# Row groups of 14, 13, 13 in a masked adjacency product, a third buffer for the negatives, and a finish split between ScalarE and GpSimd

**Profiler page.** The page is one execution under the profiler, slowest core; times in us unless marked ns, Lnnn a source line. Parts: engine busy times, 40 slices in busy tenths (PEclk is TensorE's granted clock), DMA queues, the critical chain, the costliest instruction groups (busy, mean ns, idle before and its releaser), DMA issues.

```text
span 290.4 us, 10372 instructions
## 1 busy us (share of the span) xinstructions
PE 244.6 (84%) x4736; PEld 234.9 (81%) x4736; DVE 257.4 (89%) x248; ACT 206.8 (71%) x185; POOL 206.6 (71%) x99
## 2 busy tenths in 40 slices
PE   2407978699999999799993999989897989999980
PEld 0007978699999999789993999989796989999980
DVE  0999999999999999999984999989897999999913
ACT  3586889999586588876664686767699636878830
POOL 7039578858899999945889299976745267676730
PEclk9999989599999999979998699999998999999995
DMA  7999999999999999999999999999989899999402
GB/s 202 423 402 409 417 418 416 422 374 329 421 419 415 417 420 418 415 420 417 419 421 421 416 419 419 417 418 418 414 326 366 282 392 419 413 409 408 193 2 91
DMA packets 18060, 109.30 MB, mean 376 GB/s; under 512 B 1392, under 2 KB 1472, under 8 KB 18000
## 3 DMA queue, kind: packets, MB, share of 16 engines
q1 hardware_dynamic: 17216, 105.90, 90.5%
q10 hardware_dynamic: 752, 2.66, 2.3%
q0 software_dynamic: 48, 0.08, 0.1%
HBM read 105.89 MB, written 2.62 MB: 374 GB/s over the span
## 4 chain that ended last, share of the span: by engine, by line
PE 35%; DVE 28%; DMA 19%; POOL 9%; issue 8%; SPq 0%; DVEq 0%; POOLq 0%
DMA a_ring<-adj_t 17%; DVE m_ring L530 16%; PE ps L393 14%; PE ps L395 13%; POOL neg L271 6%; PE ps L415 6%; DVE out_sb L556 3%; DVE stats L491 3%; POOL x_sb L258 2%; DMA x_sb<-x 2%; DVE out_sb L478 1%; POOL h_full L256 1%; DVE ps L515 1%; PE ps L405 1%; DVE rem_m L522 1%
## 5 line engine op out<-in xcount | busy, mean ns | idle before, releaser
L530 DVE SCALAR_TENSOR_TENSOR m_ring<-ps,label_col,a_ring 128x1920 bf16<-128x1920 uint8 (+1 forms) x117 | 221.1, 1946 | 12.8 <-DMA a_ring<-adj_t 11.0
L393 PE MATMUL ps<-h_sb,m_ring 128*128 128x129 f16 x1560 | 199.3, 225 | 30.4 <-DVE m_ring L530 12.9
L337 ACT ACTIVATE junk<-a_ring 128x3840 uint8<-128x3840 uint16 (+3 forms) x60 | 174.5, 2908 | 61.4 <-DMA a_ring<-adj_t 56.6
L271 POOL TENSOR_SCALAR neg<-a_ring 128x3840 bf16<-128x3840 f32 (+1 forms) x57 | 168.6, 2966 | 58.7 <-PE ps L415 58.7
L395 PE MATMUL ps<-h_sb,m_ring 128*128 128x128 f16 x1560 | 199.2, 227 | 0.0
L393 PEld LDWEIGHTS ps<-h_sb,m_ring 128*128 128x128 bf16 x1560 | 156.6, 101 | 35.1 <-issue 20.4
L395 PEld LDWEIGHTS ps<-h_sb,m_ring 128*128 128x128 bf16 x1560 | 155.3, 100 | 1.3 <-issue 1.1
L415 PE MATMUL ps<-h_sb,neg 128*128 128x1 f16 x1520 | 46.4, 163 | 0.6 <-issue 0.4
L415 PEld LDWEIGHTS ps<-h_sb,neg 128*128 128x128 bf16 x1520 | 44.2, 96 | 0.9 <-issue 0.8
L321 ACT ACTIVATE h_full<-x_sb,shift,rstd 128x128 f32<-128x128 f32 x40 | 15.8, 479 | 3.3 <-issue 2.1
L248 POOL CAST h_sb<-h_full 128x1280 f16<-128x1280 f32 x4 | 5.0, 1260 | 13.1 <-ACT h_full L321 13.1
(11 more groups left out here) (57 smaller groups left out, 49.5 us busy)
## 6 DMA issues: line engine op xcount, KB each, us to landing
a_ring<-adj_t SPq DMA_DIRECT2D x38, 1920.0 KB, 15.3
a_ring<-adj_t SPq DMA_DIRECT2D x19, 1160.0 KB, 8.4
x_sb<-x SPq DMA_DIRECT2D x4, 640.0 KB, 16.2
h_full<-h ACTq DMA_DIRECT2D x4, 640.0 KB, 9.1
a_ring<-adj_t SPq DMA_DIRECT2D x2, 960.0 KB, 13.3
result<-out_sb SPq DMA_DIRECT2D x2, 960.0 KB, 14.9
result<-out_sb SPq DMA_DIRECT2D x1, 640.0 KB, 3.3
a_ring<-adj_t SPq DMA_DIRECT2D x1, 580.0 KB, 6.2
```

Source lines behind the costliest of these rows:

```text
L271: nc.gpsimd.tensor_scalar(neg[:, n % 2, 0:nb, 0:w], a_ring[:, q % SLOTS, 0:nb, 0:w], 0.0, -BIG, ALU.min, ALU.max).then_inc(neg_made, 1)
L337: nc.scalar.activation(junk[k % 2][:, 0:nb * w].rearrange("p (b i) -> p b i", i=w), a_u16[:, q % SLOTS, 0:nb, 0:2 * w:2], ACT.Copy, accum_ ...
L393: nc.tensor.matmul(acc(k, 0, W1), m, h_sb[:, b, 0:W1], start=(b == 0 and k % PER_BANK == 0), stop=False, skip_group_check=True)
L530: nc.vector.scalar_tensor_tensor(m_ring[:, at % MR, 0:WIDTH[g]], label_row[g], label_col[:, b:b + 1], a_ring[:, q % SLOTS, b % 2, 0:WIDTH[ ...
```

**Timings so far.**

- time, median of 3 runs: 291.27 us (289.29 to 291.39)
- profiled execution: 292.26 us, span 290.4 us
- busy share of the span: TensorE 84%, VectorE 89%, ScalarE 71%, GpSimd 71%
- mean granted TensorE clock: 0.947 of full
- DMA: 109.30 MB, mean 376 GB/s
- chain that ended last: TensorE 35%, VectorE 28%, DMA 19%, GpSimd 9%, no wait shown 8%

**Reference program.**

```python
# x: 5000 x 128, adj: 5000 x 5000 of zeros and ones, h0: 5000 x 128, y: 5000 x 16 one-hot, all f32
h = relu(layernorm(x))
m = adj * (y @ y.T)                      # keeps the edges between equal labels
m = m / maximum(sum(abs(m), axis=1), 1e-12)
out = x + 0.9 * (m @ h) + 0.1 * h0
```

**Change tried.** The groups become 14, 13 and 13 tiles. The `neg` tile gets three buffers, and TensorE folds a chunk's negatives in right after the blocks of the same chunk. The remainder of 8 source nodes enters the sums of groups 1 and 2 at chunk 3, no longer at chunk 17. For groups 0 and 1 the finish leaves VectorE: ScalarE, after its low-bit sum of the next group's chunk 0, reads each tile's accumulator out of PSUM with the reciprocal as scale, and GpSimd, after the negatives of the next group's chunk 2, adds the base to the whole group in one instruction, for which the store then waits. Group 2 is finished as before.

```diff
--- before.py
+++ after.py
@@ -18,7 +18,7 @@
 
 
     PER_BANK = 3
-    GROUP = [15, 15, 10]
+    GROUP = [14, 13, 13]
     NG = len(GROUP)
     FIRST = [sum(GROUP[:g]) for g in range(NG)]
     WIDTH = [min(N, (FIRST[g] + GROUP[g]) * P) - FIRST[g] * P for g in range(NG)]
@@ -32,6 +32,7 @@
     CHUNKS = (NB + 1) // 2
     SLOTS = 5
     MR = 6
+    NEGS = 3
     PART = 10
     RELU_AT = (-1, 3, 5, 9)
     STAGES = [slice(0, PART), slice(PART, B)]
@@ -76,7 +77,7 @@
 
         a_ring = sb("a_ring", [P, SLOTS, 2, GW], F32)
         m_ring = sb("m_ring", [P, MR, GW], BF16)
-        neg = sb("neg", [P, 2, 2, GW], BF16)
+        neg = sb("neg", [P, NEGS, 2, GW], BF16)
         junk = [sb(f"junk{n}", [P, 2 * GW], U8) for n in range(2)]
         x_sb = sb("x_sb", [P, B, F], F32)
         h_full = sb("h_full", [P, 2, PART, F], F32)
@@ -136,7 +137,7 @@
         relu_ready, h_ready, base_ready = sem("relu_ready"), sem("h_ready"), sem("base_ready")
         rem_masked, masked = sem("rem_masked"), sem("masked")
         neg_made, neg_used = sem("neg_made"), sem("neg_used")
-        checked, m_used, rows_ready = sem("checked"), sem("m_used"), sem("rows_ready")
+        checked, m_used, rows_ready, out_ready = sem("checked"), sem("m_used"), sem("rows_ready"), sem("out_ready")
         sums_closed = sem("sums_closed")
         out_stored = sem("out_stored")
         dve_step, bad_cleared = sem("dve_step"), sem("bad_cleared")
@@ -183,7 +184,10 @@
             sp.dma_start(y_sb[:, :, :], y[:, :, :]).then_inc(y_loaded, 16)
 
             def store_group(g):
-                sp.wait_ge(rows_ready, FIRST[g] + GROUP[g])
+                if g < NG - 1:
+                    sp.wait_ge(out_ready, g + 1)
+                else:
+                    sp.wait_ge(rows_ready, FIRST[g] + GROUP[g])
                 sp.dma_start(out[:, FIRST[g]:FIRST[g] + GROUP[g], :], out_sb[:, 0:GROUP[g], :]).then_inc(out_stored, 16)
 
             for g, c in every:
@@ -266,10 +270,17 @@
                 q = place[g, c]
                 n, nb, w = signs_by(q), len(blocks_of(c)), WIDTH[g]
                 pool.wait_ge(a_loaded[q % SLOTS], 16 * (q // SLOTS + 1))
-                if n >= 2:
-                    pool.wait_ge(neg_used, n - 1)
-                nc.gpsimd.tensor_scalar(neg[:, n % 2, 0:nb, 0:w], a_ring[:, q % SLOTS, 0:nb, 0:w], 0.0, -BIG,
+                if n >= NEGS:
+                    pool.wait_ge(neg_used, n - NEGS + 1)
+                nc.gpsimd.tensor_scalar(neg[:, n % NEGS, 0:nb, 0:w], a_ring[:, q % SLOTS, 0:nb, 0:w], 0.0, -BIG,
                                         ALU.min, ALU.max).then_inc(neg_made, 1)
+
+            def add_base(g):
+                nb = GROUP[g]
+                pool.wait_ge(rows_ready, FIRST[g] + nb)
+                pool.wait_ge(base_ready, -(-(FIRST[g] + nb) // PART))
+                nc.gpsimd.tensor_tensor(out_sb[:, 0:nb, :], out_sb[:, 0:nb, :], x_sb[:, FIRST[g]:FIRST[g] + nb, :],
+                                        ALU.add).then_inc(out_ready, 1)
 
             split_part(0)
             pool.wait_ge(label_row_ready, NG)
@@ -277,6 +288,8 @@
             for g, c in every:
                 if not sign_on_act(g, c):
                     find_negatives(g, c)
+                if g > 0 and c == 2:
+                    add_base(g - 1)
                 if (g, c) == (0, 6):
                     place_remainder()
                 for n in range(B // PART):
@@ -327,6 +340,14 @@
                 if n >= 2:
                     act.wait_ge(base_ready, n - 1)
                 act.dma_start(h_full[:, n % 2, :, :], h0[:, n * PART:(n + 1) * PART, :]).then_inc(h0_loaded[n % 2], 16)
+
+            def scale_rows(g):
+                if g > 0:
+                    act.wait_ge(out_stored, 16 * g)
+                act.wait_ge(recip_ready, g + 1)
+                for k in range(GROUP[g]):
+                    nc.scalar.activation(out_sb[:, k, :], acc(k, 0, F), ACT.Copy, scale=recip[:, k:k + 1],
+                                         ).then_inc(rows_ready, 1)
 
             def check_low_bits(g, c):
                 q = place[g, c]
@@ -357,6 +378,8 @@
                         relu_part(n)
                     if H0_AT[n] == (g, c):
                         load_h0(n)
+                if g > 0 and c == 0:
+                    scale_rows(g - 1)
                 if sign_on_act(g, c):
                     check_signs(g, c)
 
@@ -412,7 +435,7 @@
                 pe.wait_ge(neg_made, n + 1)
                 for s in range(len(blocks_of(c))):
                     for k in range(GROUP[g]):
-                        mm = nc.tensor.matmul(ps[:, 0, SIGN_COL:SIGN_COL + 1], neg[:, n % 2, s, k * P:(k + 1) * P],
+                        mm = nc.tensor.matmul(ps[:, 0, SIGN_COL:SIGN_COL + 1], neg[:, n % NEGS, s, k * P:(k + 1) * P],
                                               h_sb[:, 0, F:W1], start=False, stop=False, skip_group_check=True)
                 mm.then_inc(neg_used, 1)
 
@@ -420,10 +443,10 @@
                 for c in range(CHUNKS):
                     for b in blocks_of(c):
                         sum_block(g, b)
-                    if c == CHUNKS - 3:
+                    if c == (17 if g == 0 else 3):
                         sum_remainder(g)
-                    if c > 0 and not sign_on_act(g, c - 1):
-                        sum_negatives(g, c - 1)
+                    if not sign_on_act(g, c):
+                        sum_negatives(g, c)
                 nc.tensor.matmul(ps[:, 0, SIGN_COL:SIGN_COL + 1], m_rem[:, FIRST[g] * P:FIRST[g] * P + P],
                                  m_rem[:, 0:1], start=False, stop=True, skip_group_check=True).then_inc(sums_closed, 1)
 
@@ -580,7 +603,6 @@
                         mask_remainder()
                     if g > 0 and c == 0:
                         finish_sums(g - 1)
-                        finish_rows(g - 1)
             finish_sums(NG - 1)
 
             dve.wait_ge(checked, CHECKS + 2)
```

**After the run.** New time over old: 1.0091, so slower.

The changed kernel takes 293.11 us, median of 7 runs (292.32 to 293.26), against 290.64 us for the kernel before, also median of 7 runs (289.29 to 291.39). The ratio is 1.0091, with a 95% interval of 1.0066 to 1.0116: 0.9% slower.

The account below looks back on a forecast made before the run. The prediction took the loads to bound the kernel, near 418 GB/s in most slices with two dips. Its terms, -5.3 - 1.2 - 3.5 + 2.5 + 1.8 = -5.7 us, gave 285.5 us, with 281 to 290 us expected.

Parts of the forecast that it names:

- the loads' early dip: Dip of the loads at slices 9 and 10, worth 2.3 us, of which the prediction counted 1.2 us as gain.
- The strongest way to a slower time: TensorE waits for late GpSimd negatives, about 4 us at six places; low-bit sums hold slots: about 295 us; slower: chance 0.08.
- The dip of the loads at the second group switch: Deeper dip at slices 30 to 33; its disappearance was counted as 5.3 us of gain.
- the loop: At the second dip, loads waited 27.0 us for GpSimd's negatives to free slots, GpSimd 17.7 us for TensorE's buffer.
- the split finish and the moved remainder: VectorE loses 29 finish rows, the remainder leaves the second group's end; TensorE starts the last group earlier: 3.5 us gain.
- ScalarE's reads: 13 or 14 reads at about 0.48 us take 6.5 us against VectorE's 4: 2.5 us loss at the switch that counts.
- The wider last group: Last group of 13 tiles: three more rows (0.8 us) and a larger store (about 1 us), 1.8 us on the tail.

**Why the prediction was wrong.**

**The main cause of the slowdown.** With a third buffer for the negatives, GpSimd no longer stopped at about 30 us, and its 3.18 us instructions ran on beside VectorE's small f32 operations on the second part of the layer-norm statistics. Two of these took 3.08 and 3.12 us in place of 0.19 and 0.22 us, each ending 0.04 to 0.06 us after a GpSimd instruction ended. Making GpSimd wait, before the negatives of chunks 2 and 3, until VectorE had the second variance and the shift, and changing nothing else, brought the changed kernel from 293.11 to 286.85 us. The third buffer alone, in the kernel before, took it to 294.3 us (ratio 1.0143, 1.0077 to 1.021); with the same waits that kernel took 289.94 us. The cause is shown from both sides.

The Trainium skill, page "SBUF — State Buffer", section "SBUF: two separate sides", states that VectorE and GpSimd share a port pair under an exclusive lock, which a VectorE operation with two SBUF inputs needs while a GpSimd operation reads SBUF. The trace agrees: the operations that were held have two inputs in SBUF. The mask, one of whose two tensors is in PSUM, was not held: in the changed kernel two masks took 4.08 us from 36.71 us, with GpSimd idle, and 4.07 us from 51.92 us, beside its negatives.

**How a 6 us delay on VectorE reached the end.** The collision delayed the shift operation to 41.95 us; with the waits added it came at 36.03 us. Two ways led from there to the loads, since a load needs a slot that VectorE, ScalarE and GpSimd have all finished with. VectorE works in order, so its masks came late behind its statistics: two loads waited 7.8 and 4.9 us for them and were issued only at 40.8 and 46.2 us. And ScalarE's normalization waits for the shift, GpSimd's split of h waits for ScalarE, and the negatives of the next chunk stood behind that split: GpSimd sat idle 10.16 us, and the next load, which needed those negatives, was issued only at 54.0 us. With the waits added, these three loads were issued at 34.9, 40.2 and 48.0 us. The loads fell to 229 GB/s in one slice. They lost 6.6 us between 44 and 73 us, against 1.2 us with the waits added. The loads run at about 418 GB/s from there to the end of the second group, so nothing gives the loss back. VectorE's copy behind the closing of the second group came 5.8 us later than with the waits (205.08 against 199.31 us), the one behind the last 6.5 us later (282.15 against 275.60 us).

**The step that failed: a freer GpSimd was counted as gain alone.** The prediction read GpSimd's wait for TensorE as the lock of a loop that only cost time. The same wait, early on, kept GpSimd out of VectorE's way. So the sum took the loads' early dip, 2.3 us deep, as 1.2 us of gain, and had no term for a loss there; the dip became 6.6 us. The profile before showed what such a meeting costs: one check on VectorE (L478) started at 46.12 us, 0.10 us behind a GpSimd negative, and took 3.96 us; in the changed kernel it started just ahead of one and took 0.81 us.

```profile
46.02 3.39 POOL L271 TENSOR_SCALAR neg<-a_ring 128x3840 bf16<-128x3840 f32 x1 [0.37 <-PE ps L415]
46.12 3.96 DVE L478 SCALAR_TENSOR_TENSOR out_sb<-y_sb 128x640 f32<-128x640 f32 x1
```

The strongest way to a slower time that the prediction named was another one, TensorE waiting for the negatives at six places for 4 us each, with ScalarE's low-bit sums holding slots. TensorE waited 5.0 us for them in all. ScalarE did hold slots (14.1 us of the load queue's waits from 205 to 240 us), with no dip of the loads there.

**The dip of the loads at the second group switch was priced at 5.3 us and was worth less.** It went away in the changed kernel, as forecast, but little waited for those loads. In the kernel before VectorE's masks waited 1.4 us in all for them from 205 to 240 us, and TensorE, which sets the pace of the last group, was busy for 58.58 of the 60 us from 222 to 282 us.

```profile
DVE m_ring L530 <- DMA a_ring<-adj_t: 1.4, 2, 1.2
...
222.00:282.00 60.00, 58.58 (x1175) 56.77 (x1176) 53.39 (x49) 40.12 (x42) 36.64 (x18) 0.97 0.83 326
```

The first row is a wait: total us, times, longest. The second is a window of the kernel before: start and end, length, then busy us and instructions of TensorE, its weight loads, VectorE, ScalarE and GpSimd, then granted clock, DMA share and GB/s. By these two, loads that arrive sooner could gain about 3 us at most, an estimate: the masks' 1.4 us and the 1.4 us in which TensorE stood still. With the early collision removed, the kernel with a 2.9 us dip left (groups of 15, 15, 10) took 286.70 us and the one with none (14, 13, 13) 286.85 us. That pair differs in its tail as well, so no run shows what the dip alone is worth.

**Of two steps credited together, one brought nothing.** The prediction had the third buffer and the earlier folding break the loop together. In the kernel before, with the collision held off, the buffer changed nothing (289.94 us, ratio 0.9995, 0.9968 to 1.0023), and the dip stayed. TensorE still folded each chunk's negatives a chunk late, and GpSimd waited up to 7.1 us for it. From there, with the old groups and the same waits, folding at once and moving the remainder brought 1.6 us (to 288.35 us), the split finish about as much again (to 286.70 us). The prediction had 1.0 us for the split finish and the moved remainder together, 3.5 us of gain less 2.5 us for ScalarE's reads.

**ScalarE's reads were mis-sized.** The prediction took 0.48 us each from the mean duration, but neighbours overlap: 14 of them took 3.73 us, 0.27 us each, VectorE's rate. It also took 29 rows off VectorE, where 40 less the last group's 13 is 27.

```profile
120.32 3.73 ACT L349 ACTIVATE out_sb<-ps,recip 128x128 f32<-128x128 f32 x14 [1.31 <-DVE recip L571]
```

TensorE stood 3.3 us at the second switch until the first bank had been read by ScalarE, against 1.7 us for VectorE's rows before; 2.3 us of it had passed when the reads began.

**The wider last group** cost 1.2 us in the tail, where 1.8 us was said: 9.25 us from its closing to the end in place of 8.05. With the collision removed, no difference shows between the two sets of groups (286.85 and 286.70 us). With the collision in place the new groups took 293.11 us and the old ones 290.51 us. In part this is that the collision cost the loads 5.4 us with the new groups and 4.2 us with the old (the early losses with it less those without it); the rest stays open.

**What is left of the gain.** Without the collision the change is worth 1.0% (286.85 us, ratio 0.9896, 0.9837 to 0.9955), about 3 us, where the prediction had 5.7 us.

**What to carry to other kernels.**

Before giving an engine another buffer, look at what its waits keep it away from: list what it will now run beside, above all small two-input VectorE operations on a chain that feeds everything behind it. A train of such operations can wait for one whole GpSimd instruction each, so their price is the length of GpSimd's instruction, not their own. A dip in the loads is worth only what the engine behind them idles in that stage: read that engine's busy time in the window, and what its own suppliers waited for, before pricing the dip.

**What was not expected of the hardware.**

Operations of 0.2 us on 30 columns took 3.08 to 3.34 us beside GpSimd's reads of SBUF, in each of the three kernels with a third buffer and no holds, and each ended within 0.07 us of a GpSimd instruction's end. VectorE's batch statistics, which read one SBUF tensor, kept their time: in the kernel after 30 of them took 5.89 us from 22.53 us, beside GpSimd, and 10 of them 2.03 us from 7.02 us, with GpSimd idle.
